# Graph network kernel: GpSimd's gathers are paced by VectorE's progress in masking picks

## What was changed

GpSimd gets a wait ahead of the gathers 0, 5, 10, ... of a chunk. At gather i it wants as many of the same chunk's picks masked as correspond to its place in the chunk, less `LEAD` = 2; where that number is not over zero, and in the first two chunks of a pass, it doesn't wait. With 38 gathers and 14 picks the waits are at gathers 10, 15, 20, 25, 30 and 35, for 1, 3, 5, 7, 9 and 10 picks; in pass 0, with 32 gathers and 20 picks, from gather 5 on, for 1, 4, 7, 10, 13 and 16.

```diff
+LEAD = 2
...
                     if c >= 2:
                         pool.wait_ge(d_gbfree, NCH * k + c - 1)
                     for i in range(TC - OFF[k]):
+                        kept = i * OFF[k] // (TC - OFF[k]) - LEAD
+                        if c >= 2 and i % 5 == 0 and kept > 0:
+                            pool.wait_ge(d_keep, PICK[k].call0 + c * OFF[k] + kept)
                         o = (c % 2) * TC * 36 + i * width
                         t = c * TC + i
                         pool.indirect_dma_start(gb[:, o:o + width], None, table, at(idx[:, t:t + 1])).then_inc(l_gat[k][c % 2], 16)
```

## The computation

```python
messages = x[src] * edge_probs[:, None] * weight          # layer 0: 1 pass
out = segment_sum(messages, dst)
xj = hx[edge_src]                                         # layer 1: 2 passes
m = einsum('ei,eio->eo', xj, W); agg = segment_sum(m, edge_dst)
e = leaky_relu(alpha_s[src] + alpha_d[dst], SLOPE)        # layer 2: 2 passes
out = segment_sum(h[src] * alpha[:, :, None], dst)
for r in range(8):                                        # layer 3: 2 passes
    s = segment_sum(x[src] * mask_r[:, None], dst); out = out + s / cnt @ W[r]
```

## The kernel as it stood

| | before |
|---|---|
| time, median of 3 | 36,993.97 us |
| profiled execution, its own time | 37,013.04 us |
| its span | 37,011.7 us |
| granted TensorE clock, mean | 0.731 |
| TensorE matmul busy | 19,835.6 us (54%) |
| VectorE busy | 18,318.8 us (49%) |
| GpSimd busy | 16,095.0 us (43%) |
| ScalarE busy | 2,910.9 us (8%) |
| gather queue (software), share of 16 DMA engines | 5.3% |
| load and store queue (hardware), share of 16 DMA engines | 16.6% |

### One profiled run, no edit

One profiled execution on the slowest core, in us unless ns is written; L12 is line 12 of the kernel. 1 busy time (PEld: TensorE's weight loads), 2 busy tenths in 40 slices (PEclk: granted clock), 3 DMA queues, 4 the chain that ended last, 5 costly groups with the idle time before them and its releaser, 6 DMA issues.

```text
span 37011.7 us, 276253 instructions
## 1 busy us (share of the span) xinstructions
PE 19835.6 (54%) x89726; PEld 9384.5 (25%) x89726; DVE 18318.8 (49%) x38447; ACT 2910.9 (8%) x6609; POOL 16095.0 (43%) x16846
## 2 busy tenths in 40 slices
PE   3455545555545555544444466666555555666665
PEld 1122222222222222222222222222222223222222
DVE  4455555555545555535555544444444443444443
ACT  2333300000000000000000000000000000000000
POOL 4444444444444444444444444444344444343434
PEclk7777767777767777767777677777677776777777
DMA  3222211111111111112222122222222221111111
GB/s 97 73 84 86 85 46 51 51 52 51 46 44 50 52 52 51 48 45 76 76 76 77 52 60 63 62 61 63 58 77 75 76 77 57 46 44 46 45 45 39
DMA packets 1271680, 2237.21 MB, mean 60 GB/s; under 512 B 386665, under 2 KB 737274, under 8 KB 1261818
## 3 DMA queue, kind: packets, MB, share of 16 engines
q1 hardware_dynamic: 729380, 2025.85, 16.6%
q0 software_dynamic: 538944, 192.26, 5.3%
q10 hardware_dynamic: 1942, 1.43, 0.0%
HBM read 1597.46 MB, written 620.66 MB: 60 GB/s over the span
## 4 chain that ended last, share of the span: by engine, by line
another core or an unknown queue 32%; DVE 26%; PE 21%; issue 14%; DVEq 6%; ACT 1%; DMA 0%; POOL 0%; ACTq 0%; SPq 0%; POOLq 0%
PE psB L764 17%; DVE Sb L1280 5%; DVE xT L1160 4%; DVE prod L1321 4%; DVE sub L1166 2%; DVEq L1165 2%; DVE xT L1156 2%; PE psB L835 2%; DVEq L1189 1%; DVE arena L1127 1%; PE psB L901 1%; DVE arena L1190 1%; PE psA L795 1%; DVE prod L1324 1%
## 5 line engine op out<-in xcount | busy, mean ns | idle before, releaser
L764 PE MATMUL psB<-xp,arena 128*128 128x476 bf16 x26040 | 6967.2, 421 | 5890.9 <-DVE xT L1160 3205.7
L764 PE MATMUL psB<-ext,arena 128*128 128x308 bf16 (+1 forms) x17388 | 3599.5, 357 | 2903.7 <-issue 2291.2
L764 PEld LDWEIGHTS psB<-xp,arena 128*128 128x128 bf16 x26040 | 2625.3, 108 | 9904.3 <-issue 7375.5
L1156 DVE TENSOR_TENSOR xT<-psB,XT 128x616 bf16<-128x616 f32 (+1 forms) x1860 | 1803.3, 978 | 4564.0 <-remote 3526.7
L1160 DVE TENSOR_TENSOR xT<-psB,sub 128x476 bf16<-128x476 f32 x2976 | 1916.5, 645 | 4114.7 <-remote 3498.9
L528 POOL DMA_INDIRECT gb<-tab3b,typi x2356 | 2228.8, 946 | 3325.3 <-DVE prod L1411 2485.0
L528 POOL DMA_INDIRECT gb<-tab1b,srci x2356 | 2289.1, 972 | 3100.6 <-DVE prod L1326 2291.5
L528 POOL DMA_INDIRECT gb<-tab1a,srci x2356 | 2291.7, 973 | 3026.5 <-DVE prod L1326 2274.4
L528 POOL DMA_INDIRECT gb<-tab2b,srci x2356 | 2223.2, 944 | 2616.9 <-DVE prod L1387 1917.2
L835 PE MATMUL psB<-w2as,hid 64*128 64x256 f32 x12896 | 2166.5, 454 | 2048.8 <-issue 1201.3
L1321 DVE TENSOR_TENSOR prod<-psB,gb 128x1024 f32<-128x1024 f32 x1612 | 1974.3, 1225 | 2579.8 <-remote 2051.4
(11 more groups left out here) (337 smaller groups left out, 19398.2 us busy)
## 6 DMA issues: line engine op xcount, KB each, us to landing
arena<-oh_d SPq DMA_DIRECT2D x1861, 448.0 KB
hid<-oh_d SPq DMA_DIRECT2D x639, 448.0 KB
oh_d<-arena SPq DMA_DIRECT2D x558, 448.0 KB
ext<-oh_d SPq DMA_DIRECT2D x290, 448.0 KB
S2a<-Sb SPq DMA_DIRECT2D x62, 1404.0 KB
S2b<-Sb SPq DMA_DIRECT2D x62, 884.0 KB
ext<-in_attrT SPq DMA_DIRECT2D x404, 128.0 KB
S3a<-Sb SPq DMA_DIRECT2D x62, 832.0 KB
```

What stands on the lines that cost most here:

```text
L764: m = pe.matmul(psB[b][:, o:o + W], pk.onehot(n)[:, g, u * P:(u + 1) * P], pk.part(g, q).bitcast(BF16), start=g == 0, stop=g == NB - 1)
L1156: v.tensor_tensor(to.rearrange("p (b f x) -> p b f x", b=2, x=2 * JB), psB[b][:, :].rearrange("p (b w) -> p b w", b=2)[:, :, 0:W].rearrang ...
```

## Measured

New time over old: 0.8287, so faster.

The changed kernel takes 30,665.47 us (median of 4 runs, 30,625.68 to 30,670.01) against 37,000.35 us (4 runs) for the kernel before on the same chip. The ratio is 0.8287, with a 95% interval of 0.8275 to 0.8298: 6,335 us less. The time lies inside the range given, 835 us under the point.

What follows compares the result with a forecast made beforehand. No engine was taken as full; unnamed waiting, 11,840 us or about 27 us per chunk, was the cost. Saving 12 to 17 us in 434 chunks, less late arrivals, nets 5,500 us: 31,500 us, range 28,500 to 35,500 us.

Steps and rivals of the forecast that it cites:

- The prediction's picture: In pass 6, something TensorE and VectorE need comes only when GpSimd pauses; VectorE idles 39.47 us until just after the burst.
- no gather lands too late: The last group waits for 10 of 14 picks, so gathers still land before their chunk is needed.
- late arrivals: Some gathers arriving late, set against 5,200 to 7,400 us saved; 5,500 us was taken as the net gain.
- the one-hot loads: Named, with "or the like", as what TensorE and VectorE need and get only when GpSimd has paused.
- The DMA's 7 GB/s: DMA rate in the burst's later part in pass 6, against 68 GB/s in its first 15 us and 81 after.
- the stall that stays: 10 to 15 us of stall left per chunk against 27 before, saving 12 to 17 us in each of 434 chunks.
- The step: When the picks stall, GpSimd halts after five to ten gathers (6 to 12 us) instead of running through 38.
- the sum: 12 to 17 us saved in each of 434 chunks, 5,200 to 7,400 us; net of late arrivals 5,500 us.
- The way to the slower side: Stalls follow each gather, last gathers end some 2 us late per chunk: about 37,900 us; slower by over 0.2%: 0.09.

## Review

### Why the prediction was right, and where it was off

**Right: the idle time belongs to the length of GpSimd's gather bursts, and breaking them up gives it back.** That is the main cause of the measured gain of 6,335 us. Before, 32 to 38 gathers went out in one row in every chunk, 1.25 us apart; in a chunk of pass 6, some 14 us into the row, TensorE slowed to a crawl and VectorE stood idle for 39 of 88.6 us, until just after the row ended. With pauses of 2 us after every five gathers, tied to nothing but the gathers' own landing, the kernel took 27,722.67 us, less than the 30,665.47 us of the change, and the part of the chain that ended last in which the profile cannot name the wait fell from 32% to 3%. With the gathers replaced by as many fills on GpSimd it took 22,304.36 us. The prediction's picture, that what is missing comes only once GpSimd pauses, held in this; what is missing it had wrong, as said below.

**Right: no gather lands too late.** The last group waits for 10 of 14 picks, and the list of VectorE's waits after the change has none for a chunk's gathers. The prediction took 5,500 us out of a range of 5,200 to 7,400 us because of late arrivals; the 800 us between that and the middle of the range weren't needed.

**Not the reason: that the gathers now keep step with the picks.** With one such tie per chunk, at gather 20, the kernel took 35,121.67 us, and with pauses for its own landings but no tie 27,722.67 us, both against 36,672.15 us. The pick counter serves only as a brake that happens to be at hand.

**Wrong: the one-hot loads as what it is that comes late.** The prediction spoke of "the one-hot loads or the like" that come only when GpSimd pauses. With nearly all of those loads left out the kernel took 36,664.85 us against 36,672.15 us, with the same 40 us of stall per chunk. The DMA's 7 GB/s in the stalled stretch was an effect: SyncE issues the next load only when TensorE has used up a tile, and it issued none between 34,070 and 34,117 us. TensorE itself crawls, one matmul in up to 2.8 us where 14 take 5.7 us otherwise, and its signals reach VectorE, ScalarE and SyncE late, all three within 0.15 us at 34,117.2 us. The Trainium skill, "DMA: Bandwidth & Descriptors", section on queues, rings and completion order, says that each DMA engine takes the queues that have work in turn; that speaks against starved loads as well, and the run without them agrees.

**Mis-sized: the stall that stays.** The step said that GpSimd "now halts after five to ten gathers", and put 10 to 15 us of remaining stall on each chunk. The unknown part of the chain after is 19 us per chunk, against 27 us before. The eight gathers from 30 on run into the first ten of the next chunk, which have no wait, so a stream (a row of gathers without a break) of more than 12 is left about once per chunk (458 such streams for 434 chunks, 448 before, but shorter); in a chunk of pass 6 it has 18 and carries a stall of 20 us. 3,914 gathers still go out after the 12th of their stream (11,091 before). The time came out near all the same, and that was luck: the chain's "issue" part (time in which an engine waits for nothing that the profile shows), which the sum left alone, gave another 3,030 us: 5,180 before, 2,150 after. That part may well be the same crawl, seen from TensorE, whose slow matmuls carry this name in the profile, but it was not split up. A saving of 8 us per chunk where 12 to 17 were expected, plus 7 us per chunk that were not expected, is 15 us in each of 434 chunks.

**The way to the slower side,** stalls that follow each gather and are only moved by spreading them, to about 37,900 us, did not happen. It has a grain of truth: with pauses for the landing at every tenth gather in place of every fifth the kernel took 32,788.56 us (36,915.34 us without them), and no chunk's row of gathers was longer than 10 there. A pause gives back only a few gathers' worth.

**Left open:** what in TensorE's path a gather takes up. It is not the granted clock, which in the stalled 33 us was 0.54 and so near the lower of its two levels, 1.2 GHz: at that level a matmul takes 0.56 us and not 2.8, and the crawl begins while matmuls still take 0.36 us (at 34,078 and 34,080 us). It is not a lock between VectorE and GpSimd either: in the stalled stretch VectorE executes nothing and the gathers take 0.94 to 0.95 us as elsewhere, and a masking of 476 numbers takes 645 ns beside a gather and 646 ns clear of one. The Trainium skill, "SBUF — State Buffer", section on who interferes with whom, knows of such a lock: on a port pair that the two share, which VectorE uses in its 2-port modes, whoever comes second blocks for a whole instruction. This case shows the like of it beside the fills that stood in for gathers, where a TENSOR_SCALAR of 256 numbers took 509 ns on average against 280 ns clear of them (296 ns beside a gather), and that kernel did not stall. Gathers with fewer rows, or at other addresses, were not tried.

### What to carry to other kernels

When idle time of several engines starts some way into a long row of indirect DMAs of GpSimd and ends with it, try to cut the row. Here pauses of about 2 us after every five took a quarter off the time, although GpSimd then became the limit, and the wait need not be for the consumer: one for its own landings did. Size the pause with care, as 3.9 us in place of 2 gave nearly all of the gain away (35,201.58 against 36,915.34 us). Mind loop borders too: with the waits of the change, the tail of one chunk and the head of the next made one long stream, with a stall of 20 us. When a transfer seems to be missing in a stall, look whether it was issued at all before calling it slow.

### What the runs showed of the hardware that was not expected

- A row of gathers of 128 rows each, 1.25 us apart, brings TensorE from 14 matmuls in 5.7 us down to one in up to 2.8 us, although the software queue that carries them takes only 5.3% of the DMA engines' time over the kernel, and all queues together 8% in the stalled stretch. In the chunk of pass 6 looked at, it leaves the first 14 us unharmed, and VectorE, ScalarE and SyncE resume together some 6 us after its end (34,111 and 34,117 us).
- Every fifth gather with a pause of 2 us: 3% unknown waits in the chain. Every tenth with such a pause: 25%. The effect outlasts a pause at whose end all gathers have landed.
- As many fills on GpSimd in place of the gathers, 757 ns each on average, leave 3% of unknown waits.
- With fills in place of the gathers 14,368 us of 36,672 went, although GpSimd's share of the chain before was 0%.
